# Two halves of the heads packed into one output product, and a start without zero transfers

### What does this kernel compute?

```python
x = x + attn_a(layernorm(x), Wq, bq, Wk, bk, Wv, bv, Wo, bo)
x = x + ffn(layernorm(x), ...)         # x @ (W + up_aux @ lora_up @ lora_down @ down_aux).T + b
x = x + attn_b(layernorm(x), w_q, s_q, b_q, ...)
x = x + ffn(layernorm(x), ...)
# in attn: scores = q @ k.T / sqrt(8) per head; softmax; out = attn @ v; out @ Wo.T + bo
```

### What does the change do?

The value tile of a row j gets 96 columns: values of half 0 in columns 0 to 15, sums in 16 to 47, values of half 1 in 48 to 63. Half 0 is multiplied by columns 0 to 31, half 1 by columns 32 to 63, so the values of half 1 come out on the rows where half 0 has its sums. The factors in DRAM have zeros where a half has its sums; GpSimd multiplies both halves and then adds them (`ctxw`, `ctxn`), and `y` takes one product for each of the two token tiles with one weight matrix. The zeros and the initial value tiles are written by memsets on VectorE and GpSimd instead of by DMA, and the first stack is loaded in two halves of heads.

```diff
-        rsum_dram = nc.dram_tensor("rsum_dram", [8, COPIES, 16, 32], F32, kind="Internal").ap()
+        scale_dram = nc.dram_tensor("scale_dram", [8, 2, 2, T], F32, kind="Internal").ap()
...
-        vpad = sb("vpad", [128, 4, TT, 2, 8, 32])
+        vpad = sb("vpad", [128, 4, TT, 2, 4, 96])
...
+        def fill_vpad(engine, queue, rings, done):
+
+            first, last = rings[0], rings[-1] + 1
+            engine.memset(vpad[:, first:last], 0.0).then_inc(done, 1)
+            queue.wait_ge(done, 1)
+            for ring in rings:
+                for s in range(TT):
+                    for i in range(2):
+                        engine.memset(vpad[:, ring, s, i, :, 16 + i:48:2], 1.0).then_inc(done, 1)
...
-            def fill():
-
-                for stack in (qs, ks):
-                    sp.dma_start(stack[0:ROW0], io["zeros"].partition_broadcast(ROW0)
-                                 .unsqueeze(1).broadcast_to((ROW0, 4, H * T))).then_inc(fill_in, 16)
-                sp.dma_start(vpad.rearrange("p q s i h d -> p q (s i h d)"), io["vpad"].partition_broadcast(128)
-                             .unsqueeze(1).broadcast_to((128, 4, TT * 2 * 8 * 32))).then_inc(vpad_in, 16)
+            sp.dma_start(scale_dram.rearrange("g w r t -> g (w r t)"), io["zeros"]).then_inc(fill_in, 16)
...
-                        for i in range(2):
-                            sp.dma_start(rs[64 * i:64 * i + 64, :], o_sb[16 + i:128:32, n.ring(-1, 2)]
-                                         ).then_inc(rsum_in, 16)
+                        for r in range(2):
+                            for i in range(2):
+                                sp.dma_start(rs[32 * (2 * r + i):32 * (2 * r + i) + 32, :],
+                                             o_sb[16 * (1 - r) + i:128:32, n.ring(-1, 2), r]).then_inc(rsum_in, 16)
...
+                    halves = [(0, H, stacks_in)] if n.c > -3 else [(0, H // 2, early_in), (H // 2, H, stacks_in)]
+                    for low, high, done in halves:
+                        q_rows = q_dram[n.ring(3, 2), :, :, low:high].rearrange("s d h t -> (s d) (h t)")
...
-                    for e in range(COPIES):
-                        sp.dma_start(rsum_dram[:, e], rinv[:, :]).then_inc(rinv_out, 16)
+                    for r in range(2):
+                        sp.dma_start(scale_dram[:, r, r].rearrange("g (c n) -> g c n", n=32), rinv[64 * r:64 * r + 64, :]
+                                     ).then_inc(rinv_out, 16)
...
                     reach(pool, rb_in, n, 32, -1)
+                    reach(pool, norm_ok, n, 1, -2)
+                    nc.gpsimd.tensor_tensor(ctxw[:, :, :], o_sb[:, n.ring(-2, 2)], rb[:, :, :], ALU.mult
+                                            ).then_inc(ctxw_ok, 1)
+                    reach(pool, ctxw_ok, n, 1, -1)
                     reach(pool, y_ps, n, 1, -2)
-                    nc.gpsimd.tensor_tensor(ctxn[:, :, :], o_sb[:, n.ring(-2, 2)], rb[:, :, :], ALU.mult
-                                            ).then_inc(norm_ok, 1)
+                    nc.gpsimd.tensor_tensor(ctxn[:, :], ctxw[:, 0], ctxw[:, 1], ALU.add).then_inc(norm_ok, 1)
...
                 if n.c == FIRST + 1:
-                    pool.wait_ge(consts_in, N_CONST)
+                    fill_vpad(nc.gpsimd, pool, (0, 1), vpad_pool)
...
+            def clear_below(ring):
+
+                nc.vector.memset(qs[0:ROW0, ring], 0.0).then_inc(zeros_ok, 1)
+                nc.vector.memset(ks[0:ROW0, ring], 0.0).then_inc(zeros_ok, 1)
...
+                if n.c == FIRST:
+                    clear_below(0)
+                if n.c == FIRST + 1:
+                    fill_vpad(nc.vector, dve, (2, 3), vpad_dve)
+                if n.c == FIRST + 2:
+                    clear_below(1)
+                    clear_below(2)
+                if n.c == FIRST + 3:
+                    clear_below(3)
...
-                if h == 0:
+                    pe.wait_ge(zeros_ok, 8)
+                if h == 0 and n.c == -2:
+                    pe.wait_ge(early_in, STACKS)
+                if h == (0 if n.c > -2 else H // 2):
                     reach(pe, stacks_in, n, STACKS, 3)
...
-                        last = mm(ps_pv[32 * j:32 * j + 32, r], vpad[:, n.ring(off, 4), s, i, r * 4 + j, :],
+                        last = mm(ps_pv[32 * j:32 * j + 32, r], vpad[:, n.ring(off, 4), s, i, j, 32 * r:32 * r + 32],
...
-                        for r in range(2):
-                            last = mm(bank[:, i * C:i * C + C], ctxn[:, r, i * 128:i * 128 + 128], woP[a][r],
-                                      start=(r == 0), stop=(r == 1))
+                        last = mm(bank[:, i * C:i * C + C], ctxn[:, i * 128:i * 128 + 128], woP[a],
+                                  start=True, stop=True)
```

More of the change, by code:

```diff
@@ L28 @@
 LN_EPS = 1e-5
-COPIES = 2
 FIRST, LAST = -6, TURNS + 3
@@ L112 @@
     "pack_second": [("cos_t", 128, 512), ("sin_t", 128, 512), ("wqT1", 128, 128), ("wkT1", 128, 128)]
-                   + [(f"{w}{a}{r}", 128, 128) for a in range(2)
-                      for w, r in (("wvT", ""), ("woT", ""), ("woP", 0), ("woP", 1))],
+                   + [(f"{w}{a}", 128, 128) for a in range(2) for w in ("wvT", "woT", "woP")],
     "pack_rows": [("bo0", 128, 128), ("bo1", 128, 128), ("bf", 128, 128), ("scal", 128, 4)],
@@ L149, in build @@
                                              for f in ("wqT", "wkT", "wvT", "woT", "cols", "bo"))
-        woP = [[packed[f"woP{a}{r}"] for r in range(2)] for a in range(2)]
+        woP = [packed[f"woP{a}"] for a in range(2)]
         bf_rows, scal = packed["bf"], packed["scal"]
@@ L186, in build @@
         rb = sb("rb", [128, 2, T])
-        ctxn = sb("ctxn", [128, 2, T])
+        ctxw = sb("ctxw", [128, 2, T])
+        ctxn = sb("ctxn", [128, T])
         xb = sb("xb", [128, TT, C])
@@ L207, in build @@
         setup_pe, setup_dve, setup_pool = sem("setup_pe"), sem("setup_dve"), sem("setup_pool")
-        vpad_in = sem("vpad_in")
+        zeros_ok, vpad_pool, vpad_dve = sem("zeros_ok"), sem("vpad_pool"), sem("vpad_dve")
+        early_in = sem("early_in")
         xa_in = sem("xa_in")
@@ L231, in build @@
         pv_ps = sem("pv_ps")
-        o_ok, rinv_ok, norm_ok = sem("o_ok"), sem("rinv_ok"), sem("norm_ok")
+        o_ok, rinv_ok, ctxw_ok, norm_ok = sem("o_ok"), sem("rinv_ok"), sem("ctxw_ok"), sem("norm_ok")
         y_ps, xb_ok, x1_ok, x1b_ok = sem("y_ps"), sem("xb_ok"), sem("x1_ok"), sem("x1b_ok")
@@ L260, in build @@
         N_FIXED = 6
+        FILLS = 32
+        VPAD_FILLS = 1 + 2 * TT * 2
         def pair_of(tensor, n, off):
@@ L294, in step @@
                 if job == "parts" and n.has(4):
+                    if n.c == -2:
+                        sp.wait_ge(early_in, STACKS)
                     reach_all(sp, n, (parts_ok, 1, 5, 0), (stacks_in, STACKS, 3, 0))
@@ L327, in step @@
                     if n.has(-1):
-                        waits += [(rsum_in, 32, -1, 0), (o_ok, 1, 0, 0), (rinv_ok, 1, -1, 0)]
+                        waits += [(rsum_in, 64, -1, 0), (o_ok, 1, 0, 0), (rinv_ok, 1, -1, 0)]
                     if store:
@@ new lines, in step @@
+                    for low, high, done in halves:
+                        q_rows = q_dram[n.ring(3, 2), :, :, low:high].rearrange("s d h t -> (s d) (h t)")
+                        sp.dma_start(qs[ROW0:KMAX, n.ring(3, 4), low:high],
+                                     q_rows.unsqueeze(1).broadcast_to((PARTS * D, PARTS, (high - low) * T))
+                                     ).then_inc(done, 16)
+                        k_rows = k_dram[n.ring(3, 2), :, :, low:high].rearrange("d s h t -> (d s) (h t)")
+                        for a in range(PARTS):
+                            sp.dma_start(ks[ROW0 + a * PARTS * D:ROW0 + (a + 1) * PARTS * D, n.ring(3, 4), low:high],
+                                         k_rows).then_inc(done, 16)
@@ L353, in step @@
                 if job == "reciprocals" and n.has(-1):
                     reach_all(sp, n, (rinv_ok, 1, 0, 0), (rb_in, 32, -1, 0))
-                    for e in range(COPIES):
-                        sp.dma_start(rsum_dram[:, e], rinv[:, :]).then_inc(rinv_out, 16)
-                    reach_all(sp, n, (rinv_out, 16 * COPIES, 0, 0), (norm_ok, 1, -1, 0))
-                    back = rsum_dram.rearrange("(i j) e c n -> i (j e) (c n)", i=2)
+                    if n.c == 1:
+                        sp.wait_ge(fill_in, FILLS)
@@ L360, in step @@
+                    for r in range(2):
+                        sp.dma_start(scale_dram[:, r, r].rearrange("g (c n) -> g c n", n=32), rinv[64 * r:64 * r + 64, :]
+                                     ).then_inc(rinv_out, 16)
+                    reach_all(sp, n, (rinv_out, 32, 0, 0), (norm_ok, 1, -1, 0))
+                    back = scale_dram.rearrange("(i j) w r t -> i (j w) (r t)", i=2)
                     for i in range(2):
-                        sp.dma_start(rb[i:128:2], back[i].unsqueeze(1).broadcast_to((4 * COPIES, 16 // COPIES, 512))
```

(51 more changed lines are left out.)

### What does the profiler show before the change?

The page is one execution under the profiler, slowest core; times in us unless marked ns, Lnnn a source line. Parts: engine busy times, 40 slices in busy tenths (PEclk is TensorE's granted clock), DMA queues, the critical chain, the costliest instruction groups (busy, mean ns, idle before and its releaser), DMA issues.

```text
span 1055.7 us, 31063 instructions
## 1 busy us (share of the span) xinstructions
PE 1000.6 (95%) x9868; PEld 667.1 (63%) x9868; DVE 815.8 (77%) x1801; ACT 846.9 (80%) x1858; POOL 684.0 (65%) x924
## 2 busy tenths in 40 slices
PE   3499999999999999999999999999999999999994
PEld 2155666666666666666666666666666666666653
DVE  1387788888888888888888888888888888887842
ACT  4259898888888888888888888888888888887682
POOL 6677888888988888886565455545554555455233
PEclk9999999999999999999999999999999999999997
DMA  8554465556455545555654565555555655654411
GB/s 226 158 142 120 131 160 140 148 150 166 143 137 165 143 135 155 153 152 141 169 151 136 155 172 147 143 159 158 148 140 157 170 146 139 158 162 139 108 47 54
DMA packets 153498, 153.70 MB, mean 146 GB/s; under 512 B 34526, under 2 KB 135006, under 8 KB 143838
## 3 DMA queue, kind: packets, MB, share of 16 engines
q1 hardware_dynamic: 153414, 152.64, 52.6%
HBM read 114.85 MB, written 35.65 MB: 143 GB/s over the span
## 4 chain that ended last, share of the span: by engine, by line
PE 86%; DVE 6%; DMA 3%; issue 2%; POOL 1%; ACT 1%; SPq 1%; DVEq 0%; POOLq 0%; ACTq 0%
PE ps_pv L714 24%; PE ps_mx L701 22%; PE ps_st L688 21%; PE ps_small L760 6%; DVE mx L609 5%; PE ps_small L774 3%; PE ps_small L766 3%; PE ps_small L745 3%; PE ps_small L742 2%; PE ps_small L731 2%; PE ps_small L752 1%; DMA pack_rows<-in_pack_rows 1%; DMA k_dram<-part 1%; DMA ks<-k_dram 1%; DVE stat L575 0%
## 5 line engine op out<-in xcount | busy, mean ns | idle before, releaser
L609 DVE TENSOR_REDUCE mx<-ps_mx 128x2 f32<-128x512 f32 x1024 | 687.4, 688 | 187.2 <-PE ps_mx L701 176.3
L493 ACT ACTIVATE pt<-ps_st 128x512 f32<-128x512 f32 x1024 | 593.3, 598 | 142.2 <-PE ps_st L688 136.1
L701 PE MATMUL ps_mx<-ks,qs 100*128 100x256 bf16 x2048 | 400.9, 278 | 23.7 <-DMA ks<-k_dram 14.2
L688 PE MATMUL ps_st<-qs,ks 102*128 102x256 bf16 x2048 | 393.1, 274 | 0.8 <-ACT pt L493 0.7
L714 PE MATMUL ps_pv<-pt,vpad 128*32 128x256 f32 x4096 | 274.1, 385 | 0.8 <-ACT pt L493 0.5
L688 PEld LDWEIGHTS ps_st<-qs,ks 102*128 102x128 bf16 x2048 | 177.5, 97 | 128.3 <-issue 74.9
L701 PEld LDWEIGHTS ps_mx<-ks,qs 100*128 100x128 bf16 x2048 | 186.6, 99 | 100.9 <-DVE mx L609 50.9
L441 POOL TENSOR_TENSOR x1b<-x,pack_rows 128x256 f32<-128x256 f32 x64 | 46.7, 730 | 211.6 <-DVE x L634 174.6
L714 PEld LDWEIGHTS ps_pv<-pt,vpad 128*32 128x32 f32 x4096 | 107.0, 109 | 98.8 <-issue 44.3
L418 POOL TENSOR_TENSOR ctxn<-o_sb,rb 128x512 f32<-128x512 f32 x64 | 81.5, 1274 | 14.5 <-DMA rb<-rsum_dram 14.5
L760 PE MATMUL ps_small<-pack_second,ctxn 128*128 128x128 f32 x512 | 81.2, 282 | 7.4 <-POOL ctxn L418 7.2
(11 more groups left out here) (70 smaller groups left out, 977.7 us busy)
## 6 DMA issues: line engine op xcount, KB each, us to landing
qs<-q_dram SPq DMA_DIRECT2D x64, 576.0 KB
ks<-k_dram SPq DMA_DIRECT2D x192, 192.0 KB
rb<-rsum_dram SPq DMA_DIRECT2D x128, 128.0 KB
q_dram<-part SPq DMA_DIRECT2D x64, 192.0 KB
k_dram<-part SPq DMA_DIRECT2D x192, 64.0 KB
xa<-in_x SPq DMA_DIRECT2D x16, 256.0 KB, 3.0
xr<-in_x SPq DMA_DIRECT2D x16, 256.0 KB, 3.8
mid<-x SPq DMA_DIRECT2D x16, 256.0 KB, 5.7
```

The lines of the kernel that those rows point to most:

```text
L493: nc.scalar.activation(pt[:, u, h % 4], ps_st[:, ST_BANK[h]], ACT.Exp, scale=float(D) ** -0.5).then_inc(exp_ok, 1)
L609: nc.vector.tensor_reduce(mx[:, n.ring(2, 2), :, h], ps_mx[:, h % 2], AX, ALU.max, negate=True).then_inc(mx_ok, 1)
L688: last = mm(ps_st[:, ST_BANK[h], s], ks[0:KALL, r, h, s * 128:s * 128 + 128], qs[0:KALL, r, h, :], start=True, stop=True)
L701: last = mm(ps_mx[:, h % 2, i], qs[0:KMAX, r, h, i * 128:i * 128 + 128], ks[0:KMAX, r, h, :], start=True, stop=True)
```

### What were the times without the change?

| what | before |
|---|---|
| time, median of 3 | 1053.47 us |
| profiled execution | 1057.52 us, span 1055.7 us |
| busy PE / DVE / ACT / POOL | 1000.6 / 815.8 / 846.9 / 684.0 us |
| granted PE clock, mean | 0.995 |
| busy in 100 to 300 us, PE / DVE / ACT / POOL | 198.57 / 162.18 / 174.99 / 168.26 us |
| busy in 600 to 800 us, the same | 199.68 / 169.29 / 169.22 / 106.11 us |
| PE work in 0 to 30, 30 to 60 us | 11.84, 15.88 us |
| DMA share in 0 to 30 us, 100 to 300 us | 0.83, 0.54 |
| first scores product (L701) of the chain | at 42.34 us |
| PE waits for `ctxn` (L418) | 7.2 us in 2 waits |

### Did it help?

New time over old: 0.9756, so faster.

The changed kernel takes 1028.92 us (median of four runs, 1027.68 to 1031.62); the kernel before, with one more run beside the three of above, 1054.24 us. The ratio is 0.9756, with an interval of 0.9723 to 0.979: 25 us less, within the forecast range and 1 us from the forecast.

What follows compares the result with a forecast made beforehand. TensorE's instruction order was taken to set the pace in every turn. From 1053.5 us, 24 off for output products, 2 added in the drain and 3 off at the start gave 1028 us, range 1018 to 1042 us.

Steps and rivals of the forecast that it cites:

- Output products: In every turn, eight PE records become four: about 0.45 us a turn, 29 us over 64 turns, taken as 24 us.
- The extra GpSimd pass and the two extra transfers: In first-half turns, the 0.73 us pass fits GpSimd's 1.96 us wait for ScalarE; the transfers of sums stay off the path.
- The normalised rows: In a first-half turn, ready some 3 us before the output products want them.
- SyncE, forecast to issue for 1.2 us more: Two more small transfers of sums lengthen SyncE's issuing by about 1.2 us a turn, off the path.
- In the drain, forecast at 2 us: In the drain the product waits for GpSimd, so the pass and the transfers cost about 2 us.
- The start, forecast at 3 us net: At the start, 5 us off the chain of transfers, with about 2 us given back by memsets.
- 5 us off the transfers: At the start, fewer constants, no zero transfers and a half stack first should take 5 us off.
- 2 us back for memsets: At the start, memsets on VectorE and GpSimd give back about 2 us of the 5 us.
- The half stack: At the start, loading a half stack first, counted with fewer constants and no zero transfers in the 5 us.
- GpSimd's first-half turn would become the longest: Rival, first half: extra pass and waits cost 0.9 us over 32 turns; slower by over 0.5% given 0.05.
- memsets hold VectorE for 15 us after the stack has arrived: Rival, start: large memsets and vpad fills hold VectorE 15 us past first stack's arrival; slower by over 0.5% given 0.05.
- that rival: GpSimd's longer first-half turns and VectorE's fills together cancel the gain, ending near 1062 us; slower by over 0.5% given 0.05.

### Why was the prediction right?

The main cause of the 25 us is the halved count of output products: 22.4 us of the traces' difference lie between the first and the last turn. A turn's length is set by TensorE's fixed order of instructions, and each half of the output product now holds that order for 0.22 us instead of 0.45. With half of the products left out and nothing else changed, the kernel before went from 1055.5 to 1035.1 us; with the products issued twice, the changed kernel had the turns of the kernel before again (15.51 and 15.08 us beside 15.46 and 15.08) and took 1052.8 us. The rest is the start, where the small transfers on the path no longer stand behind bulk ones.

**Output products, forecast 24 us.** The distances in one turn gave 0.45 us, or 29 us over 64 turns, of which some was expected to be lost to engines that run beside TensorE. Between the first and the last turn 22.4 us came off. The lost part is one wait: with both products shorter, a scores product behind them comes 0.07 us before VectorE has freed its bank (0.29 us of distance instead of 0.22). The same distance of 0.29 us is there in the kernel before with half of the products left out, where the second-half turn is the same 14.71 us, so it is VectorE's maxima and not the new work that cost it.

**The extra GpSimd pass and the two extra transfers, forecast as free in the turns.** Right. The pass takes 0.727 us, and GpSimd waited 2.0 us a turn for ScalarE ahead of the rotation; 0.86 us of that is left. The normalised rows, forecast to be ready some 3 us early, are ready 2.5 to 2.6 us before the product in the first half. SyncE, forecast to issue for 1.2 us more, takes 2.35 us for the four transfers of sums in the drain and took 1.19 us for two. With the products twice but pass and transfers in place, the turn was no longer than before in the second half and 0.05 us longer in the mean of the first, by three long turns whose cause stays open. In the second half GpSimd is busy for some 60% of the time. In the drain, forecast at 2 us, the path from the last copy of the attention output to the end grew from 19.9 to 21.3 us, since there the product waits for GpSimd (8.6 us in two waits, 7.2 before). The four traced kernels with the pass took 20.8 to 21.5 us there, the two without it 19.5 and 19.9 us.

**The start, forecast at 3 us net, was mis-sized.** The direction was right, but the gain was some 6 to 9 us. In the traces the three kernels with the old start have the first copy of the attention output at 84.2 to 87.0 us and the three with the new one at 78.4 to 80.5 us: 6.3 us between the means. The difference of two ratios gives 8.7 us (0.9838 with the old start in the changed kernel, 0.9756 with the new one, whose intervals are wide), and the kernel with the products twice, which keeps the new start, is only 2.8 us faster than the kernel before, with some 3 us of it given back in turns and drain.

Forecast were 5 us off the transfers and 2 us back for memsets. The term that was too small is the first one. In the traces the time from the store of the first parts to the load that needs it went from 10.2 to 3.6 us, as the store no longer stands behind the zeros and value tiles that were sent ahead; with these sent by DMA again it took 11.1 us. In each of the three kernels that send them, the store landed 1.6 us after the value tiles had landed (31.4 and 33.0 us, 29.6 and 31.2 us, 31.2 and 32.8 us). The half stack, part of those 5 us in the forecast, is worth nothing: with the first stack whole the kernel took 1029.8 us. The memsets gave back little. They hold TensorE until 33.5 us, but the second scores product stands behind a transpose whose input is only ready at 35.9 us. The last GpSimd pass ahead of that input starts 1.1 us later than before (34.76 us instead of 33.66), and in front of that chain VectorE, with its fills and with copies that took longer beside GpSimd, ends its set-up of the weights 1.7 us later (19.1 us for the start of its last step instead of 17.4). So some 1 us is what was given back, where 2 us were forecast.

The forecast total of 1028 us came 1 us from 1028.9 by luck in the sizes: the turns gave 22.4 us and not 24, the start more than its 3. The two traces part by 29.5 us (8.5 at the start, 22.4 in the turns, 1.4 given back in the drain), the medians by 25.3. The traced execution of the kernel before, at 1057.5 us, is 3 us slower than its median, and about 2 of the 8.5 us at the start are most likely TensorE's pace in the changed kernel's one traced execution: the kernel with the products twice has the same start and the first copy 2.0 us later, at 80.5 us.

**The rivals.** That GpSimd's first-half turn would become the longest did not happen: its slack never came to zero. That memsets hold VectorE for 15 us after the stack has arrived did not either: a memset over 28 rows of 2048 words took 1.76 us, and the last was done at 33.5 us, 2.9 us after the half stack was complete and when the whole stack would have landed. Nor do the two terms of that rival make its 1062 us: 0.9 us over 32 turns and 15 us, put on the 1028 us, are 1072 us. The Trainium skill, page "VectorE: DVE Perf Modes", section "Zero memsets can be issued as uint32 (trn2)", says that a zero memset over bf16 can be issued as uint32 with half the elements; the trace agrees, as the 4096 bf16 elements of a row appear as 2048 uint32.

### What carries over to other kernels?

When one engine's fixed order sets the turn, read the price of a group from the distance between the starts of its neighbours (0.45 us for four records), not from its busy time, and then look a few instructions on for the wait that becomes the next limit; here that wait took 0.07 of 0.44 us. Work added on another engine is free as long as the wait that it eats is there in every turn: write down that slack (2.0 us) beside the addition (0.73 us). At a start, ask which small transfer on the path stands behind large ones that nobody needs yet; removing these was worth more than cutting the needed load in two. And before the starts of two single executions are compared, compare the distances of TensorE's instructions in them: here one of two equal starts was 2.0 us shorter by an earlier rise of TensorE's pace.

### What did the runs show of the hardware that was not expected?

- Copies on VectorE stretched when GpSimd worked beside them. In the kernel before, the cast of 128x128 took 0.20 us and the two copies into `bv_rep` 0.34 us; in the changed kernel, with GpSimd in its rotation passes of 128x512 from 12.82 us on, they took 1.05 and 1.43 us. With the old start in the changed kernel they took 0.20 and 0.34 us again. The Trainium skill, page "SBUF — State Buffer", section "SBUF: two separate sides", says that VectorE in its two-port modes and GpSimd share one pair of ports as an exclusive lock, held for a whole instruction; the trace agrees with the direction, since the cast ends at 14.16 us beside a GpSimd pass that ends at 14.08, but no run here isolates the lock. In the two other kernels with the new start the cast started later into that pass and took 0.72 and 0.73 us, ending 0.09 and 0.08 us after it. That these copies ran in a two-port mode is not shown.
- One traced execution has a wait that the others hardly have: in the kernel before with half of the products left out, TensorE waited 5.2 us in 8 waits for the row maxima on their way through SyncE's queue. The changed kernel, with the same turn and still more transfers in that queue, waited 0.2 us in one wait, with the first stack whole 1.3 us in three, and the kernel before not at all. It was the slowest of six executions; whether the wait belongs to the kernel or to that execution was not settled.
- TensorE made its first scores at half of its later pace, until 49.5 to 72.1 us by the execution, and the granted clock of the profile does not show it. For the kernel before it reads 1.00 from the start, but two-record groups of bfloat16 stand 0.43 us apart until 72.1 us and 0.22 us apart after it:

```profile
70.43 0.63 PE L688 MATMUL ps_st<-qs,ks 102*128 102x256 bf16 x2
70.86 0.63 PE L701 MATMUL ps_mx<-ks,qs 100*128 100x256 bf16 x2
71.28 0.64 PE L688 MATMUL ps_st<-qs,ks 102*128 102x256 bf16 x2
...
72.80 0.38 PE L701 MATMUL ps_mx<-ks,qs 100*128 100x256 bf16 x2
73.02 0.38 PE L688 MATMUL ps_st<-qs,ks 102*128 102x256 bf16 x2
73.24 0.28 PE L738 MATMUL ps_small<-ident_bf,mxp 128*128 128x128 bf16 x2
```

  The changed kernel has the fast pace from 49.5 us; from 56.4 to 63.2 us it falls back, and there the granted clock reads 0.50, which is 1.2 of 2.4 GHz, with the groups again 0.43 us apart; then it stays fast. Ahead of that fall, from 50 to 56 us, TensorE was busy for 4.26 of 6 us, with waits of up to 0.40 us for VectorE's maxima. The stretch at the low level (length, busy times of PE, PEld, DVE, ACT and POOL, granted clock, DMA share, GB/s):

```profile
56.40:63.10 6.70, 6.49 (x29) 4.09 (x28) 5.16 (x8) 2.53 (x7) 6.54 (x8) 0.50 0.52 150
```

  With the first stack whole it did the same at the same times to 0.2 us, and with the old start in the changed kernel 7 us later. With the products twice there was one rise, at 65.9 us, and no fall, in the kernel before with half of the products one at 67.5 us. So the 0.50 marks no loss against the other kernels, which had that pace up to there and beyond: the 7 us of fast pace ahead of it are the likely reason why the changed kernel made its first copy of the attention output (`ps_pv`) 2.0 us before the kernel with the products twice, whose rows agree with its own to 0.1 us up to 49 us.
